# Last message pass of a graph network: loads in groups, a second issuing engine, and source sums read four tiles at a time

## The chip, the cores and the metric

One Trainium2 chip, one of its cores, one launch. The metric is the time of the device for one execution, in microseconds (us). Engines are called by their short names: PE multiplies matrices (PEld is its weight load), DVE, ACT and POOL work on rows, SP issues transfers and waits. A "q" behind a name is that engine's sequencer, the part that reads instructions, loads registers and issues transfers.

## The reference, cut to what matters

Four layers of a graph network run one after the other over 3125 nodes and 53125 edges, with 128 features for each node and each edge. Edges come sorted by their target node. Two places of the reference matter here: the sum of edge features by source node (first layer), and the message pass of the last layer.

```python
# first layer: both ends of an edge take its features
edge_aggr = edge_aggr.at[row].add(edge_attr).at[col].add(edge_attr)

# last layer
m_in = jnp.concatenate([x[row], x[col], edge_attr], axis=-1)
h = jax.nn.relu(m_in @ msg_w1 + msg_b1)
messages = h @ msg_w2 + msg_b2
summed = jax.ops.segment_sum(messages, col, num_segments=num_nodes)
...
u_in = jnp.concatenate([x, aggregated], axis=-1)
updated = jax.nn.relu(u_in @ upd_w1 + upd_b1) @ upd_w2 + upd_b2
```

## The kernel before, in words

**Sums by source, `sum_blocks` (lines 1211 to 1382).** An earlier stage has sorted the edges into tiles of 128 in DRAM (`rows_by_block`): first 138 tiles by superblock, which is a run of 241 source nodes (13 of them, with 12 or 10 tiles each), then 335 tiles by block of 128 source nodes (25 blocks, most with 13 or 14 tiles). A list `reads` says which tiles go into one load. SP loads them into a ring of `LB_IN` = 4 buffers, 3 tiles at a time in the first part (`LR2`), 4 or 5 in the second (`LR`). DVE compares the keys of one read with the node numbers (`where`, L1285) into a ring of as many one-hot buffers, PE multiplies tile by tile (L1370) and counts `nodes_summed`. SP waits for that count before it uses a row buffer again, and DVE before it uses a one-hot buffer again. In the first part POOL also copies the keys out of each read (L1263).

**Last pass, `sum_window_messages` (from line 2221).** The message of an edge starts from a row of `p_table` (source part), a row of `q_table` (target part, three bf16 pieces of a float32) and the edge's own features. 124 tiles' worth of edges, the first 62 pairs of tiles, go the way of `rows_by_block`: they come as 138 tiles sorted by source, and both table rows are picked by one-hot products on PE. The other 146 pairs (`HERE`; a pair is 256 edges) keep the order by target: POOL gathers their `p_table` rows (two indirect DMAs a pair, L2436), and a window of 24 nodes of `q_table` serves a whole pair.

The loop is a software pipeline over steps t. In step t PE turns tile t (L2683), multiplies tile t-2 (L2690 to L2694), sums tile t-4 (L2699); turns pair t-10 (L2648), multiplies pair t-12 (L2675, L2676), sums pair t-18 (L2654). ACT copies the turned tiles out of PSUM (L2578), and clips messages (L2580, L2588). DVE makes one-hots (windows L2457, L2449; tiles L2506 to L2509, every other step), adds gathered rows (L2474) and collects sums (L2488, L2498). Steps 0 to 9 have no pair, steps from 138 on no tile. From step 140 PE fills its slots with products that nobody reads (L430).

All loads of the pass but the gathers are issued by SP, in the order of its program:

- at the start: stores of `p_table`; then, four times in turn, the edge loads of four pairs (`edges`) and a store of `q_table` (L2380), until the ring holds 16 pairs; then tiles 0 to 5, each with its rows (L2357), the keys of two tiles at every other one (L2352), two pieces of `p_table` where a superblock starts (L2363, L2364) and its piece of `q_table` (`tile_window`, L2368). The last needs a node number, which SP reads from SBUF into a register first (`value_load`, L2287).
- in the loop, for m from 4 on: tile m+2 (`load_tile`), which waits until PE has turned the tiles up to three back; the pair window (`window`, L2344, with a register load at L2284); and the edge rows of pair m (L2339), with the targets of four pairs (`dst`, L2334) at every fourth. The edge rows wait for `made`, PE's count of multiplied pairs.

PE waits for tiles at L2683 and DVE at L2506, both on `tile_in`; PE waits for a pair's rows and window together on `slot_loaded`.

Of the kernel before, what the change touches and what calls it, by code (L numbers as in the profile page):

```python
# [94 lines left out]
LR = 5  # L95
LR2 = 3
LB_IN = 4
# [79 lines left out]
def build(nc, x, src, dst, ea, l0, l1, l2, l3, out):  # L177
    ctx = ExitStack()
    with ctx:
# [883 lines left out]
        hot_in_block = hot_space.take([P, LB_IN, LR2 * SBN])  # L1063
# [147 lines left out]
        def sum_blocks():  # L1211
# [4 lines left out]
            for s in range(NSB):  # L1216
                for j in range(0, cap2(s), LR2):
                    reads.append((s, base2(s) + j, min(LR2, cap2(s) - j), j == 0, j + LR2 >= cap2(s)))
            here = len(reads)
            for b in range(NB):  # L1220
                n = cap1(b)
                at = 0
                for k in ((3, 3) if n == 6 else (5, 4, 4) if n == 13 else (5, 5, 4)):
                    reads.append((NSB + b, base1(b) + at, k, at == 0, at + k == n))
                    at += k
# [6 lines left out]
            def hots_of(r):  # L1232
                u, row, k = reads[r][0:3]
                return hot_in_block[:, r % LB_IN, 0:k * width(u)].rearrange("p (k n) -> p k n", n=width(u))

            with nc.Block(no_gpsimd_drain=True) as block:
# [29 lines left out]
                def _(dve):  # L1266
# [11 lines left out]
                    def where(r):  # L1278
# [3 lines left out]
                        if r >= LB_IN:  # L1282
                            dve.wait_ge(nodes_summed.h, nodes_summed.at(r + 1 - LB_IN))
# [935 lines left out]
        tile_in = [signal(f"tile_in{r}", of_other_path=other) for r, other in enumerate((cnt_ready, tab_ready, table_out, None, None, None))]  # L2219
# [7 lines left out]
        def sum_window_messages():  # L2227
# [6 lines left out]
            ROWS2, KEYS2, HOTS2, PWINS = 6, 3, 3, 3  # L2234
# [23 lines left out]
            rows2 = table_space.take([P, ROWS2, KW])  # L2258
            keys2 = table_space.take([P, KEYS2, 2 * 2 * P], U8).rearrange("p r (j k e) -> p r j k e", j=2, k=2)
# [6 lines left out]
            hid_of = count_space.take([P, 1, NODES_AT])  # L2266
            hid_more = dst_space.take([P, 2, NODES_AT])
            q_win2 = dst_space.take([P, ROWS2, 3 * D], BF16).rearrange("p r (k f) -> p r k f", k=3)
            relued2 = dst_space.take([P, 4, D])

# [35 lines left out]
            def hid_at(k):  # L2306
                return hid_of[:, 0, :] if k % 3 == 0 else hid_more[:, k % 3 - 1, :]
# [12 lines left out]
            def starts(u):  # L2320
                return u == base2(superblock[u])

            def loads_until(u):
                return sum(32 + 16 * (v % 2 == 0) + 32 * starts(v) for v in range(u % ROWS2, u + 1, ROWS2))

            with nc.Block(no_gpsimd_drain=True) as block:
                @on(block.sync)
                def _(sp):
                    def edges(m):
                        n, q, h = PAIRS2 + m, m % RING, m // DG % (RING // DG)  # L2330
                        e = n * SLOT
                        if m % DG == 0:
                            w = min(E - e, DG * SLOT)
                            sp.dma_start(dst_of[:, h, 0:w], dst[e:e + w].partition_broadcast(3 * W)).then_inc(dst_in[h].h, 16)  # L2334
                        if m == HERE - 1:
                            sp.dma_start(rows[:, q, 0, :], ea[e:e + P, :]).then_inc(slot_loaded[q].h, 16)
                            sp.dma_start(rows[0:ELAST, q, 1, :], ea[e + P:E, :]).then_inc(slot_loaded[q].h, 16)
                        else:
                            sp.dma_start(rows[:, q, :, :], ea[e:e + SLOT, :].rearrange("(j p) w -> p j w", j=G)).then_inc(slot_loaded[q].h, 16)  # L2339

                    def window(m):
                        first = first_node(sp, m)
                        q = m % RING
                        sp.dma_start(q_win[:, q, :], q_table[bass.ds(first * 3, 3 * W), :]).then_inc(slot_loaded[q].h, 16)  # L2344

                    def load(m):
                        sp.wait_ge(made.h, made.at(m + (DG if m % DG == 0 else 1) - RING))
                        edges(m)
                        window(m)

                    def tile_keys(b):
                        sp.dma_start(keys2[:, b % KEYS2, :, :, :].rearrange("p j k e -> p (j k e)"),  # L2352
                                     keys_table[2 * b:2 * b + 2, :, :].rearrange("j k e -> (j k e)").partition_broadcast(P)).then_inc(tile_in[2 * b % ROWS2].h, 16)

                    def tile_rows(u):
                        r = u % ROWS2
                        sp.dma_start(rows2[:, r, :], rows_by_block[u * P:u * P + P, :]).then_inc(tile_in[r].h, 16)  # L2357
                        if u % 2 == 0:
                            tile_keys(u // 2)
                        if starts(u):  # L2360
# [5 lines left out]
                    def tile_window(u):  # L2366
                        first = first_of_tile(sp, u)
                        sp.dma_start(q_win2[:, u % ROWS2, :, :].rearrange("p k f -> p (k f)"),  # L2368
# [23 lines left out]
                    for m in range(DG):  # L2392
                        edges(m)
# [15 lines left out]
                    for m in range(4, HERE):  # L2409
# [5 lines left out]
                        if m >= RING:  # L2415
                            load(m)
# [629 lines left out]
```

## Time and profile before

| | |
|---|---|
| time, median of 3 runs | 1574.77 us (1573.09 to 1576.1) |
| the profiled execution | 1572.16 us, of which 1570.3 us are the span of the trace |
| sums by source | from 563 to 740 us of the span |
| last pass: steps 0 to 18, then 19 to 137 | 982 to 1041 us, 1041 to 1506 us |
| steps without tiles, last nodes, stores | 1506 to 1570.3 us |

The granted clock is that of PE: 1.00 is 2.4 GHz, 0.50 is 1.2 GHz. "Idle before" is the time in which an engine had nothing to do just before an instruction, with what ended it. Lines of SP are issues of transfers; how long a transfer takes to land is not in their time.

### The profile page before, as it was taken

The numbers are of one execution on the slowest core, as the hardware profiler recorded it, in microseconds if no ns is written. First come the engines' busy times: TensorE is split into PE (matmuls) and PEld (weight loads), VectorE is DVE, ScalarE is ACT, GpSimd is POOL, SyncE is SP. The second block draws the span as 40 slices with busy tenths as digits, with TensorE's granted clock in tenths as the row PEclk, the third lists the DMA queues.
The fourth block names the chain that finished last, engine by engine and source line by source line (L and its number), as shares of the span: only waits on it lengthen the run. The fifth ranks groups of instructions, "written<-read, shape, count | busy, mean of one in ns | idle before, by whom it ended". The sixth has DMA issues, their size and how long they took to land. (4 is left out here: it accounts for less than half of the span.)

```text
span 1570.3 us, 32614 instructions
## 1 busy us (share of the span) xinstructions
PE 1290.4 (82%) x9853; PEld 1017.1 (65%) x9854; DVE 948.4 (60%) x3095; ACT 561.7 (36%) x1522; POOL 721.8 (46%) x772
## 2 busy tenths in 40 slices
PE   6888888888888878888789989588877778777897
PEld 3555555555555556777469975477777778777786
DVE  6768777777878767655785454244444444444443
ACT  7545454544544479200331104122222222222222
POOL 4777777777777754100000005254545354445440
PEclk9999999999999999999899988788888898889898
DMA  7743334333333244775500008355555555555550
GB/s 218 235 147 107 101 107 140 103 105 103 103 110 102 71 112 115 200 224 171 44 1 2 1 1 234 87 137 141 154 143 144 134 157 143 150 144 155 142 136 24
DMA packets 246073, 190.33 MB, mean 121 GB/s; under 512 B 47274, under 2 KB 218785, under 8 KB 245761
## 3 DMA queue, kind: packets, MB, share of 16 engines
q1 hardware_dynamic: 223234, 141.29, 34.4%
q0 software_dynamic: 22656, 46.87, 10.2%
q8 instruction: 82, 1.34, 0.4%
q14 instruction: 101, 0.82, 0.2%
HBM read 144.16 MB, written 41.98 MB: 119 GB/s over the span
## 5 line engine op out<-in xcount | busy, mean ns | idle before, releaser
L2436 POOL DMA_INDIRECT between<-p_table,src_g x292 | 279.3, 957 | 608.4 <-DMA p_table<-n_nm 317.7
L854 POOL DMA_INDIRECT rows_by_block<-h_t,mean_bc x312 | 301.2, 965 | 114.1 <-issue 79.2
L430 PE MATMUL acc<-ones_b 128*128 128x512 bf16 x831 | 227.6, 393 | 24.3 <-PEq L1606 14.8
L2578 ACT ACTIVATE between<-acc 128x384 f32<-128x384 f32 (+2 forms) x156 | 72.6, 465 | 437.2 <-PE acc L2694 398.5
L1031 PE MATMUL acc<-n_nm 128*128 128x384 bf16 (+1 forms) x832 | 143.9, 296 | 86.0 <-DVE n_nm L916 84.9
L952 DVE TENSOR_TENSOR between<-between,acc 128x600 f32 x208 | 161.4, 776 | 66.1 <-issue 53.8
L1031 PEld LDWEIGHTS acc<-n_nm 128*128 128x128 bf16 x832 | 67.7, 98 | 164.5 <-DVE n_nm L916 133.0
L1370 PE MATMUL acc<-n_nm,h_t 128*128 128x128 f32 (+1 forms) x946 | 152.0, 314 | 20.6 <-DVE n_nm L1285 19.8
L1370 PEld LDWEIGHTS acc<-n_nm,h_t 128*128 128x128 f32 x946 | 130.9, 193 | 41.8 <-DVE n_nm L1285 36.1
L916 DVE TENSOR_SCALAR n_nm<-iota_w,agg_sum 128x600 bf16<-128x600 f16 x416 | 152.1, 406 | 0.0
L2683 PE MATMUL acc<-ident,n_nm 128*128 128x128 f32 x138 | 46.5, 337 | 119.6 <-DMA by_dst<-q_table 118.9
L875 ACT ACTIVATE away<-iota_b,agg_sum 128x128 bf16<-128x128 bf16 x416 | 140.8, 385 | 0.0
L2676 PE MATMUL acc<-w_msg,between 128*128 128x128 f32 x584 | 140.6, 326 | 0.0
L854 POOL DMA_INDIRECT rows_by_block<-agg_sum,mean_bc x104 | 99.9, 960 | 34.8 <-issue 25.8
L430 PEld LDWEIGHTS acc<-ones_b 128*128 128x128 bf16 x831 | 66.8, 99 | 75.5 <-issue 35.8
L886 ACT ACTIVATE bases<-acc 1x26 f32<-1x26 f32 x103 | 18.8, 182 | 261.8 <-DVE agg_sum L930 261.8
L2683 PEld LDWEIGHTS acc<-ident,n_nm 128*128 128x128 f32 x138 | 21.5, 156 | 136.3 <-DMA by_dst<-q_table 125.3
L878 ACT ACTIVATE n_nm<-away,ones 128x256 bf16<-128x256 bf16 x208 | 105.6, 508 | 6.8
L2488 DVE TENSOR_TENSOR agg_sum<-agg_sum,acc 128x24 f32 x146 | 25.9, 177 | 135.7 <-PE acc L2699 116.5
L2654 PEld LDWEIGHTS acc<-between 128*128 128x128 f32 x584 | 99.3, 214 | 3.5 <-DVE agg_sum L2488 2.1
L2676 PEld LDWEIGHTS acc<-w_msg,between 128*128 128x128 f32 x584 | 98.3, 211 | 4.7 <-issue 0.3
L2498 DVE TENSOR_TENSOR agg_sum<-agg_sum,acc 128x128 f32 x138 | 39.8, 288 | 97.2 <-DVE agg_sum L2488 71.6
(271 smaller groups left out, 2861.4 us busy)
## 6 DMA issues: line engine op xcount, KB each, us to landing
h_t<-in_edge_attr SPq DMA_DIRECT2D x78, 256.0 KB
between<-in_edge_attr SPq DMA_DIRECT2D x145, 128.0 KB
h_t<-rows_by_block SPq DMA_DIRECT2D x41, 325.0 KB, 3.4
by_dst<-q_table SPq DMA_DIRECT2D x138, 96.0 KB
between<-in_dst SPq DMA_DIRECT2D x36, 288.0 KB
n_nm<-rows_by_block SPq DMA_DIRECT2D x138, 65.0 KB
h_t<-rows_by_block SPq DMA_DIRECT2D x45, 195.0 KB, 2.6
h_t<-rows_by_block SPq DMA_DIRECT2D x31, 260.0 KB, 3.0
```

Of the source, the lines that this page charges most:

```text
L430: pe.matmul(acc[:, bank * BANK:(bank + 1) * BANK].rearrange("p (a n) -> p a n", n=P), ones_b[:, :], ones_b[:, :].rearrange("p (a n) -> p a ...
L854: pool.indirect_dma_start(rows_by_block, bass.IndirectOffsetOnAxis(ap=place_in_table[:, t:t + 1], axis=0), row_group(g)[:, j, :], None).th ...
L875: act.activation(away[:, h + j, :], iota_b[:, :], ACT.Abs, scale=-1.0, bias=lo_s[:, 2 * i + j:2 * i + j + 1])\
L878: act.activation(low_hot[:, h:h + 2, :], away[:, h:h + 2, :], ACT.Relu, scale=-1.0, bias=ones[:, 0:1]).then_inc(lows_made.h, 1)
L916: ins = dve.tensor_scalar(wide_hot[:, i % HOTB * 2 + j, :], iota_w[:, :], key_w[:, t:t + 1], None, ALU.is_equal)
L952: dve.tensor_tensor(between[:, :, bass.ds(first, W)], between[:, :, bass.ds(first, W)], acc[:, o:o + NB * WS].rearrange("p (b w) -> p b w" ...
L1031: pe.matmul(acc[:, to:to + (b1 - b0) * WS].rearrange("p (b w) -> p b w", w=WS)[:, :, 0:W], low_hot[:, h + j, :], wide_hot[:, h + j, b0 * W ...
L1370: last = pe.matmul(acc[:, o:o + w], rows_in_block[:, q, j, 0:D], hots[:, j, :], start=is_first and j == 0, stop=is_last and j == k - 1)
L2436: pool.indirect_dma_start(got[:, q, j * D:(j + 1) * D], None, p_table, bass.IndirectOffsetOnAxis(ap=src_g[:, n * G + j:n * G + j + 1], axi ...
L2578: ins = act.activation(turned[:, t % MR, c0:c1], acc[:, o + c0:o + c1], ACT.Copy)
L2654: return pe.matmul(acc[:, o:o + W], relued[:, m % MR, j, :], onehot[:, m % RING * G + j, :], start=j == 0, stop=j == G - 1)
L2676: last = pe.matmul(acc[:, o:o + P], turned[:, (m + OFF) % MR, j * P:(j + 1) * P], w_msg[:, 2, :], start=False, stop=True)
```

## The change

Sums by source: all reads have at most 4 tiles (`LR` = 4: superblocks of 12 tiles as 4, 4, 4, those of 10 as 4, 4, 2; blocks as 4, 3, 3, 3 or 4, 4, 3, 3). The ring of rows has 6 buffers, that of one-hots has 3 (`LB_HOT`).

Last pass: both rows and keys of two tiles come in one DMA each (a batch, four batches in the ring, so eight tiles where there were six), and a batch signals once for both tiles. The edge rows of four pairs come in one DMA, on the same signal as their targets. The pair windows after the first 16 are issued by ACT, at the end of its step, two pairs ahead of DVE. At the start the stores of `q_table` follow those of `p_table` directly, then come four batches of tiles, then the edge loads of 16 pairs.

```diff
-LR = 5
-LR2 = 3
-LB_IN = 4
+LR = 4
+LB_IN = 6
+LB_HOT = 3
...
-                for k in ((3, 3) if n == 6 else (5, 4, 4) if n == 13 else (5, 5, 4)):
+                for k in ((3, 3) if n == 6 else (4, 3, 3, 3) if n == 13 else (4, 4, 3, 3)):
...
-                        if r >= LB_IN:
-                            dve.wait_ge(nodes_summed.h, nodes_summed.at(r + 1 - LB_IN))
+                        if r >= LB_HOT:
+                            dve.wait_ge(nodes_summed.h, nodes_summed.at(r + 1 - LB_HOT))
...
-            ROWS2, KEYS2, HOTS2, PWINS = 6, 3, 3, 3
+            BATCHES2, HOTS2, PWINS = 4, 3, 3
...
-                    def load(m):
-                        sp.wait_ge(made.h, made.at(m + (DG if m % DG == 0 else 1) - RING))
-                        edges(m)
-                        window(m)
...
+                    def edges(k):
+                        m, h = k * DG, k % (RING // DG)
+                        e, q = (PAIRS2 + m) * SLOT, m % RING
+                        if k >= RING // DG:
+                            sp.wait_ge(made.h, made.at(m + DG - RING))
+                        w = min(E - e, DG * SLOT)
+                        sp.dma_start(dst_of[:, h, 0:w], dst[e:e + w].partition_broadcast(3 * W)).then_inc(dst_in[h].h, 16)
+                        if m + DG <= HERE:
+                            sp.dma_start(rows[:, q:q + DG, :, :], ea[e:e + DG * SLOT, :].rearrange("(s j p) w -> p s j w", s=DG, j=G)).then_inc(dst_in[h].h, 16)
...
+                    def tile_rows(b):
+                        u, r = 2 * b, b % BATCHES2
+                        sp.dma_start(rows2[:, 2 * r:2 * r + 2, :], rows_by_block[u * P:(u + 2) * P, :].rearrange("(j p) w -> p j w", j=2)).then_inc(tile_in[r].h, 16)
+                        sp.dma_start(keys2[:, r, :, :, :].rearrange("p j k e -> p (j k e)"),
+                                     keys_table[u:u + 2, :, :].rearrange("j k e -> (j k e)").partition_broadcast(P)).then_inc(tile_in[r].h, 16)
...
+                    def load_batch(b):
+                        sp.wait_ge(turn.h, turn.at(2 * b + 4 - 2 * BATCHES2))
+                        tile_rows(b)
+                        tile_windows(b)
...
-                    for m in range(DG):
-                        edges(m)
                     for k in range(0, BANKS, 2):
                         sp.wait_ge(far.h, far.at(min(k + 2, BANKS)))
                         store_q(4 * k, min(4 * k + 8, NB))
-                        for m in range((k // 2 + 1) * DG, min((k // 2 + 2) * DG, RING)):
-                            edges(m)
...
+                    for k in range(RING // DG):
+                        edges(k)
                     for m in range(4, HERE):
-                        if m + 2 < TILES_HERE:
-                            load_tile(m + 2)
+                        if m % 2 == 0 and BATCHES2 <= m // 2 + 1 < BATCHES:
+                            load_batch(m // 2 + 1)
                         if m < 4 + RING // 2:
-                            window(2 * (m - 4))
-                            window(2 * (m - 4) + 1)
-                        if m >= RING:
-                            load(m)
+                            window(sp, 2 * (m - 4))
+                            window(sp, 2 * (m - 4) + 1)
+                        if m >= RING and m % DG == 0:
+                            edges(m // DG)
...
@@ (ACT, end of its step t)
                         hide(t)
+                        if RING <= t + 2 < HERE:
+                            act.wait_ge(made.h, made.at(t + 3 - RING))
+                            window(act, t + 2)
...
@@ (PE, product of pair m)
                             pe.wait_ge(wins_ready.h, wins_ready.at(m + 1))
+                            pe.wait_ge(slot_loaded[q].h, slot_loaded[q].at(16 * (m // RING + 1)))
```

## Rows read from the trace of the kernel before

**Rows 1.** Busy time, clock and transfers by stretch: sums (two), start, steps, end.
```profile
core 0: us, PE busy (x) PEld busy (x) DVE busy (x) ACT busy (x) POOL busy (x), PEclk, DMA share, GB/s
563.00:638.00 75.00, 67.73 (x288) 53.19 (x285) 52.10 (x111) 74.21 (x51) 36.47 (x52) 0.95 0.53 125
638.00:740.00 102.00, 88.19 (x677) 79.48 (x676) 64.64 (x125) 1.47 (x3) 0.00 (x0) 1.00 0.75 216
978.00:1041.00 63.00, 39.32 (x276) 35.29 (x274) 22.00 (x75) 10.96 (x39) 22.70 (x25) 0.76 0.42 103
1041.00:1506.00 465.00, 366.49 (x2863) 345.82 (x2864) 209.61 (x754) 115.62 (x359) 224.70 (x237) 0.86 0.56 146
1506.00:1570.30 64.30, 54.75 (x416) 45.66 (x415) 29.23 (x103) 19.43 (x56) 13.20 (x14) 0.90 0.25 64
```

**Rows 2.** Waits from 1041 to 1506 us: who, for whom, total, times, longest.
```profile
PEld acc L2683 <- DMA by_dst<-q_table: 109.6, 57, 6.1
PE acc L2683 <- DMA by_dst<-q_table: 95.9, 53, 5.9
...
DVE agg_sum L2498 <- DVE agg_sum L2488: 68.4, 112, 1.0
```

**Rows 3.** SP's own waits from 1041 to 1506 us, same columns, all of them.
```profile
SPq L2339 <- PE acc L2676: 3.1, 8, 0.7
SPq L2357 <- PE acc L2694: 1.5, 5, 0.4
SPq L2334 <- PE acc L2676: 0.7, 2, 0.5
```

**Rows 4.** Timeline of SP, four steps: start us, duration us, line, transfer.
```profile
1320.55 0.36 SPq L2344 DMA_DIRECT2D between<-q_table  x1
1320.96 0.34 SPq L2357 DMA_DIRECT2D n_nm<-rows_by_block  x1
1322.24 0.35 SPq L2368 DMA_DIRECT2D by_dst<-q_table  x1
1322.63 0.44 SPq L2339 DMA_DIRECT2D between<-in_edge_attr  x1
1323.83 0.37 SPq L2344 DMA_DIRECT2D between<-q_table  x1
...
1335.35 0.37 SPq L2344 DMA_DIRECT2D between<-q_table  x1
```

**Rows 5.** Turns of tiles from 1041 us on: durations in ns, first and last start.
```profile
L2683 PE MATMUL acc<-ident,n_nm x119: 272/328/476, 1041.0 to 1506.2; 128*128 128x128 f32 x119
```

**Rows 6.** Timeline of PE: two turns of tiles in steps without a wait.
```profile
1202.31 0.27 PE L2683 MATMUL acc<-ident,n_nm 128*128 128x128 f32 x1
...
1204.78 0.27 PE L2683 MATMUL acc<-ident,n_nm 128*128 128x128 f32 x1
```

**Rows 7.** Timeline of ACT in one of these steps.
```profile
1203.51 0.49 ACT L2578 ACTIVATE between<-acc 128x384 f32<-128x384 f32 x1 [1.51 <-PE acc L2694]
...
1204.05 0.42 ACT L2588 ACTIVATE between<-between 128x256 f32<-128x256 f32 x1
```

**Rows 8.** POOL's gathers, 1041 to 1506 us: busy us, mean ns, idle before.
```profile
L2436 POOL DMA_INDIRECT between<-p_table,src_g x237 | 224.9, 949 | 237.6 <-DVE between L2474 180.0 <-issue 57.6
```

**Rows 9.** Timeline of PE: turn of tile 128, which starts a superblock.
```profile
1472.86 0.47 PE L2683 MATMUL acc<-ident,n_nm 128*128 128x128 f32 x1 [4.73 <-DMA by_dst<-q_table]
```

**Rows 10.** Timeline of DVE: the last pieces of `q_table` are made.
```profile
961.27 0.88 DVE L2538 TENSOR_TENSOR between<-by_dst,between 128x512 bf16<-128x512 f32 x2
```

**Rows 11.** Chain that ended last: the last store of `q_table`, start and length.
```profile
971.30 6.35 DMA q_table<-between
```

**Rows 12.** Sums by source, 563 to 740 us: the wait of DVE.
```profile
DVE n_nm L1285 <- DMA h_t<-rows_by_block: 57.0, 82, 2.9
```

**Rows 13.** Issues of the targets in the whole trace: ns, shortest, median, longest.
```profile
L2334 SPq DMA_DIRECT2D between<-in_dst x37: 304/430/3037, 950.8 to 1522.8; - x37
```

## What the change was predicted to do

> **What bounds the kernel now.** I began with the stretches [rows 1]. The longest is the one from 1041 to 1506 us, and it is the only one where no engine is near its limit: PE has work in 366 of 465 us, DVE in 210, ACT in 116, POOL in 225, transfers fill 0.56 of their engines, and PE's clock is granted at 0.86. So something feeds it too slowly. The waits come next [rows 2]: PE sits before the turn of a tile for 95.9 us, released by a load of the tile pass each time (109.6 us in the weight load's lane, the same waits seen there). That is nearly all of its 98.5 idle us, 0.81 a step over 118 steps. A wait for a load is either a load that takes long or one that is issued late. SP's own waits decide [rows 3]: 3.1 + 1.5 + 0.7 = 5.3 us in 465. SP, which issues every load here, almost never waits, so it is late because its queue is full of work. Its timeline shows the work [rows 4]: one round of four steps lasts 1335.35 - 1320.55 = 14.8 us, 3.7 us a step, and a superblock's start adds to it. Turns of tiles come (1506.2 - 1041.0) / 118 = 3.94 us apart [rows 5]; where PE has all it needs, 2.47 us apart [rows 6]. So a step is 2.47 of work, 0.81 of waiting and 0.66 that the work takes longer, mostly at the lower clock level after a wait. The bound is SP's queue.
>
> **The last pass: SP's work.** Costs from start to start in [rows 4], gaps between issues included: a tile's rows 0.38 (1320.96 + 0.34 and a gap of 0.04), a tile's window with its register load 1320.96 + 0.34 to 1322.24 + 0.35 = 1.29, the edge rows of a pair 0.48, a pair's window with its register load 1322.63 + 0.44 to 1323.83 + 0.37 = 1.13, targets and keys about 0.47 each (0.43 median for the targets [rows 13]). Four steps now: 4 x (0.38 + 1.29 + 0.48 + 1.13) + 2 x 0.47 + 0.47 = 14.5, against 14.8 seen. After: 2 loads of rows, 2 of keys, 4 windows of tiles, 1 of targets, 1 of edge rows: 0.76 + 0.94 + 5.16 + 0.47 + 0.48 = 7.8 us, 1.95 a step; the two pieces of p_table at a superblock's start, some 0.8 us in 10 to 12 steps, make it about 2.0. A larger DMA may be issued at the same price or slower: the targets, the largest of these, took 0.30 to 3.04 us [rows 13]. At 3.04 for both DMAs of four pairs SP would need 7.8 + 5.1 = 12.9 us, 3.2 a step; I take the median, since the long ones are few in the median's row.
>
> **What is late next.** PE needs 2.47 a step [rows 6]. POOL issues two gathers a step, each 0.949 plus some 0.3 until the next, 2.5 [rows 8], but starts 16 pairs ahead, so over the pass it needs less than that a step. DVE is busy 209.61 / 118 = 1.78 and loses 68.4 / 118 = 0.58 more to the register load between its two collects [rows 1, 2]: 2.36. ACT takes 1204.05 + 0.42 - 1203.51 = 0.96 from the tile's copy to the end of its last clip [rows 7]; the moved window adds a register load and an issue, no row shows them on ACT, and SP's 1.13 is the nearest price: 2.09. If ACT's sequencer loads the register while the arithmetic runs, it is less, down to nothing; 0.96 + 3.04 + 0.8 = 4.8 is the other end, were each issue as long as the longest of [rows 13]. I take 2.09, which PE covers. Behind ACT's new wait stands the next step's copy, for which PE waits; but it waits for a pair multiplied two PE steps earlier, so it should pass at once. Transfers would fill 0.56 x 3.94 / 2.70 = 0.82 of their engines, against 0.75 in the second part of the sums, which ran like that for 102 us [rows 1].
>
> So PE's 2.47 is the floor of the step. Five things within half a microsecond of each other don't overlap perfectly, five chunks of the last layer's update are worked in between, and a superblock's start, where PE now waits 4.73 us [rows 9], may still cost some. Bounds: 2.47 if all is hidden, 2.94 if transfers stop at a share of 0.75 (0.56 x 3.94 / 0.75). I take **2.70**, half way, and PE's clock at or near 1.00 since its waits are what drops it: 118 x (3.94 - 2.70) = **146 us**. Each 0.1 us of the step is 12 us.
>
> Two notes beside this. The Trainium skill ("DMA: Bandwidth & Descriptors", Issuing engines are not separate DMA queues) says that DMAs of all issuers share the same 16 engines, and that a second issuer saves only the sequencer's time, usually small beside the transfer. By that the moved windows give nothing and the step stays with the transfers; here the sequencer's time is 3.7 of 3.94 us and the transfers are at 0.56 [rows 1, 4], so the trace speaks against applying it. The Trainium skill ("Perfetto Trace Analysis", DMA Instruction — HWDGE (DVE, Sync)) also says that an issue first waits for a generator that sequencers share; ACT's would then be up to one issue of SP longer, 2.09 + 0.44, about 2.5 us a step and so level with PE's floor. No run here shows it, as only SP issues such loads.
>
> **The look-ahead.** At every fourth m SP now waits until PE has multiplied the pair of step m-1, then issues targets and edge rows (0.95), then at m+2 the batch m+4, m+5: 0.38 + 0.47 + 2 x 1.29 = 3.4, and DVE needs it at step m+4, some four steps later. With a landing of up to 6.1 (the longest wait in [rows 2]) that is 10.5 us of 4 x 2.70 = 10.8. It just fits, and PE's own need of the one-hots comes two steps later. That DVE now waits for the windows of both tiles of a batch costs the 1.29 that is in the 3.4.
>
> **The start.** The last piece of q_table is made at 961.27 + 0.88 = 962.15 [rows 10], but its store is issued at 971.30 and has landed at 977.65 [rows 11], behind the edge loads. Without them it lands at about 962.3 + 6.35 = 968.6, 9 us earlier. Not all of it is kept: the edge loads come later in the same queue, ahead of tiles 8 and up, and 16 pair windows are still SP's. Bounds 0 and 9; I take **5 us**.
>
> **Sums by source.** PE has work in 67.73 of 75 us of the first part and in 88.19 of 102 in the second [rows 1]; what it lacks, 7.3 + 13.8 = 21.1 us, goes with DVE's wait for loads, 57.0 us in 82 pieces [rows 12]. Now 4 x 3 = 12 tiles fit the ring in the first part and about 4 x 4.5 = 18 in the second, after it 24 and about 20. Two more buffers hide the loads of the first part. In the second transfers run at a share of 0.75, which leaves less. There are 137 reads for 126; at 0.4 us of SP for each that is 4 us of a queue that is not full. Three one-hot buffers for four still let DVE run two reads ahead. Bounds: 4 us lost, or 40 gained, if DVE's wait goes and half-clock stretches with it. I take **20 us**.
>
> **Sum.** 146 + 5 + 20 = 171 us less than the profiled execution's 1572.16: 1401. The median of the runs is 2.6 above that execution, so 1404.
>
> **Rivals.**
> (a) Loads still land too late, as bursts: 800 KB of edges and targets at once, 3.7 us at the 216 GB/s of the second sums [rows 1], sit in front of the next batch. 0.95 + 3.4 + 6.1 and part of the 3.7, over four steps, is 2.6 to 3.5; at 3.2 a step the pass gains 87 us: 1463. For it: tile loads land late even now, with a half-used link. Against it: the ring is eight tiles, not six.
> (b) SP's queue is not the bound, so the pass stays as it is, and only sums and start gain: 1550. Against it stands [rows 3].
> (c) Slower: ACT's issue blocks the copies behind it. ACT's step is 0.96 + 0.76 for the register load + the issue; it loses once the step passes 3.94 + 25 / 118 = 4.15, that is, if the issue takes over 2.4 us. The targets' longest, 3.04, gives 4.76: 118 x 0.82 - 25 = 72 us more, 1647. Against it: 0.37 us for the same DMA on SP [rows 4].
> (d) PE's clock stays at 0.86: 2.47 / 0.86 = 2.87, 1424.
>
> **How the numbers follow.** Forecast (2.47 to 2.94 a step) with (d) in it: 0.76; (a) 0.13; (b) 0.06; (c) 0.05. The forecast's own range is 1404 - 27 - 18 to 1404 + 28 + 14, about 1360 to 1446. The range reaches into (a), to 3.2 a step: 1360 to 1465. A measurement of this kernel tells about 0.2% from no change. Faster: 0.76 + 0.13 + 0.05 of (b) = 0.94; same 0.01; slower 0.05.
>
> **What would show it.** Right: turns of tiles 2.5 to 2.9 us apart, PE's wait at L2683 nearly gone, SP waiting on PE for over 100 us where it waited 5.3, ACT with issues of about 0.4 us, PE's clock near 1.00 in the pass, transfers above 200 GB/s. Sums shorter in both parts, q_table stored by about 969 us. Wrong: SP still without waits (its issues grew); PE's long waits on copies of ACT (c); DVE's wait for batches still there while SP waits (a).

## The result and the profile after

The changed kernel takes 1388.4 us (median; 1381.0 to 1394.3) beside 1574.2 of the kernel before on the same chip: a ratio of 0.883, 95% interval 0.880 to 0.885, 186 us less. The forecast was 1404. Its profiled execution took 1398.06 us, its span 1396.2, so 174.1 us less than the span before. Busy time, clock and transfers by stretch (sums in two parts, start, steps 19 to 137, end), the answer to [rows 1]:

```profile
core 0: us, PE busy (x) PEld busy (x) DVE busy (x) ACT busy (x) POOL busy (x), PEclk, DMA share, GB/s
563.00:618.00 55.00, 55.00 (x263) 49.10 (x262) 46.16 (x72) 54.42 (x37) 16.98 (x39) 0.97 0.69 161
618.00:712.40 94.40, 87.87 (x701) 82.57 (x699) 70.61 (x172) 20.74 (x17) 0.22 (x1) 1.00 0.80 237
960.00:1025.50 65.50, 36.37 (x275) 34.35 (x274) 19.70 (x67) 10.85 (x39) 22.07 (x25) 0.74 0.58 143
1025.50:1331.90 306.40, 300.40 (x2866) 294.18 (x2865) 208.56 (x754) 115.62 (x359) 224.60 (x237) 1.00 0.86 221
1331.90:1396.20 64.30, 55.30 (x415) 46.29 (x413) 28.89 (x103) 19.44 (x56) 14.10 (x15) 0.89 0.24 61
```

The fourth line is the result: 306.4 us where there were 465, and PE, which had work in 366 of those, has it in 300 of 306, at the full clock. The same work takes 66 us less of PE's time, mostly because its granted clock is 1.00 where it was 0.86 (366 x 0.86 = 315, 51 of the 66). The turns of tiles, as in [rows 5]:

```profile
L2685 PE MATMUL acc<-ident,n_nm x119: 272/273/329, 1025.5 to 1331.9; 128*128 128x128 f32 x119
```

The waits from 1026 to 1332 us, as in [rows 2], and SP's own, as in [rows 3]:

```profile
PEld acc L2685 <- DMA by_dst<-q_table: 5.6, 9, 1.0
...
PE acc L2685 <- DMA by_dst<-q_table: 3.3, 7, 0.8
```

```profile
SPq L2344 <- PE acc L2678: 42.9, 22, 6.4
SPq L2354 <- PE acc L2696: 3.4, 9, 0.6
```

118 turns in 306.4 us are 2.597 us each; the median distance is 2.47. Of the 15 us between the two, 6 are five steps of 3.67 us in which PE also works a chunk of the last layer's update. PE's 95.9 us of waiting are 3.3, and SP now waits for PE, 46.3 us. Stage by stage, from the first and last start of a line in either trace:

| stage | before | after | gain | forecast |
|---|---|---|---|---|
| sums by source (L1370, first to last) | 173.3 | 145.6 | 27.7 | 20 |
| sums' end to the last piece of q_table | 222.9 | 231.9 | -9.0 | 0 |
| that piece to the turn of tile 19 | 78.9 | 81.5 | -2.6 | 5 |
| turns of tiles 19 to 137 | 465.1 | 306.4 | 158.7 | 146 |
| all after that | 64.2 | 64.3 | -0.1 | 0 |

With 0.6 lost before the sums these make the 174.1. Three things had to be found out: whether it is really SP's queue that the steps were freed from (and by which of three parts of the change), why the start lost, and what the 9 us in an untouched stretch are.

### The profile page after: what moved, and what is told of

Its sections match the earlier page's. It is cut to its first block and busy times, and to the rows that moved or that the text cites. A ratio compares the mean times of both kernels' runs of the same rounds, so it can differ in the third digit from the quotient of the medians.

```text
span 1396.2 us, 32591 instructions
## 1 busy us (share of the span) xinstructions
PE 1216.9 (87%) x9853; PEld 971.4 (70%) x9854; DVE 948.9 (68%) x3106; ACT 561.9 (40%) x1522; POOL 703.0 (50%) x759
## 5 line engine op out<-in xcount | busy, mean ns | idle before, releaser
L854 POOL DMA_INDIRECT rows_by_block<-h_t,mean_bc x312 | 301.1, 965 | 115.9 <-issue 78.9
L430 PE MATMUL acc<-ones_b 128*128 128x512 bf16 x831 | 228.1, 394 | 25.7 <-PEq L1606 15.8
L1370 PE MATMUL acc<-n_nm,h_t 128*128 128x128 f32 (+1 forms) x946 | 138.5, 305 | 6.5 <-DVE n_nm L1285 6.0
L1370 PEld LDWEIGHTS acc<-n_nm,h_t 128*128 128x128 f32 x946 | 129.9, 191 | 15.3 <-DVE n_nm L1285 10.2
L2678 PE MATMUL acc<-w_msg,between 128*128 128x128 f32 x584 | 128.4, 302 | 0.0
L854 POOL DMA_INDIRECT rows_by_block<-agg_sum,mean_bc x104 | 99.9, 960 | 32.5 <-issue 25.8
L2655 PEld LDWEIGHTS acc<-between 128*128 128x128 f32 x584 | 89.0, 194 | 2.7 <-issue 1.1
L2678 PEld LDWEIGHTS acc<-w_msg,between 128*128 128x128 f32 x584 | 88.5, 191 | 3.1
L2655 PE MATMUL acc<-between 128*128 128x24 f32 x584 | 88.5, 233 | 1.2 <-ACT between L2585 1.0
L1037 PE MATMUL acc<-agg_sum,h_t 128*128 128x24 f32 x624 | 86.1, 256 | 0.0
L1037 PEld LDWEIGHTS acc<-agg_sum,h_t 128*128 128x128 f32 x624 | 84.1, 196 | 0.1
```

What stands on the lines that cost most here:

```text
L430: pe.matmul(acc[:, bank * BANK:(bank + 1) * BANK].rearrange("p (a n) -> p a n", n=P), ones_b[:, :], ones_b[:, :].rearrange("p (a n) -> p a ...
L854: pool.indirect_dma_start(rows_by_block, bass.IndirectOffsetOnAxis(ap=place_in_table[:, t:t + 1], axis=0), row_group(g)[:, j, :], None).th ...
L1037: pe.matmul(acc[:, o2:o2 + W], row_group(g)[:, c + j, 0:D], win_hot[:, v + j, :], start=j == 0, stop=j == 1)
L1370: last = pe.matmul(acc[:, o:o + w], rows_in_block[:, q, j, 0:D], hots[:, j, :], start=is_first and j == 0, stop=is_last and j == k - 1)
L2655: return pe.matmul(acc[:, o:o + W], relued[:, m % MR, j, :], onehot[:, m % RING * G + j, :], start=j == 0, stop=j == G - 1)
L2678: last = pe.matmul(acc[:, o:o + P], turned[:, (m + OFF) % MR, j * P:(j + 1) * P], w_msg[:, 2, :], start=False, stop=True)
```

## The experiments

Every ratio is to the kernel before, run on the same chip, with its 95% interval; that kernel's own median lay between 1571.9 and 1574.5 us in these sets of runs, so differences of 2 or 3 us between sets say nothing. "A step" is the mean distance of the turns of tiles 19 to 137 in the profiled execution.

### The changed kernel once more

No edit.

> The changed kernel itself, once more. What is asked: is the stretch between the sums and the last pass, which the change does not touch, really longer (231.7 us in the profile of the changed kernel, 222.6 before, with PE's clock granted at 0.50 from 778 to 798 us), or is that one execution's? If the change causes it, 231 to 232 us and the low clock at the same place again; if not, about 222 to 224 us. The time: 1388 us either way, the ratio to the kernel before 0.883.

1391.0 us, ratio 0.883 (0.880 to 0.886); a step 2.611. The untouched stretch took 228.1, between the two answers, so this run alone decides nothing. All kernels here share that code, and its length in their traces was 222.9 and 225.2 with the old sums, and with the new ones 223.7, 225.1, 225.3, 225.3, 225.8, 228.1, 228.1, 229.2, 230.2, 231.9 (the changed kernel) and, with four row buffers, 232.7. The same twenty us after the sums' end, 70 to 90 us on, in the changed kernel and then in the one with windows on SP (below), columns as above:

```profile
782.10:792.10 10.00, 10.00 (x51) 9.93 (x50) 6.33 (x23) 4.16 (x10) 0.00 (x0) 0.50 0.01 2
792.10:802.10 10.00, 10.00 (x82) 9.89 (x81) 7.91 (x16) 3.88 (x11) 0.00 (x0) 0.70 0.00 0
```

```profile
775.00:785.00 10.00, 9.17 (x86) 8.26 (x85) 9.52 (x32) 6.86 (x19) 0.00 (x0) 1.00 0.01 2
785.00:795.00 10.00, 10.00 (x124) 10.00 (x122) 6.43 (x16) 0.66 (x3) 0.00 (x0) 1.00 0.01 2
```

Just before, PE had work in 4.7 of 10 us in both. In the second execution the granted clock is 1.00 again (2.4 GHz) some 4 us after PE resumes work, in the first it stays at 0.50 (1.2 GHz) for 19 us, until 798. With the same sums the same code spans 223.7 to 231.9 us, so most of the 9 us belong to the execution. That the new sums add 2 or 3 of them is not excluded: there are only two traces with the old sums, and the ten with the new ones average 227.3. Without the 9 us the stages give 183, close to the 186 of the medians.

### Windows on ACT alone

The kernel before, one part of the change added, at the end of ACT's step:

```diff
-                        edges(m)
-                        window(m)
+                        edges(m)
...
+                        if RING <= t + 2 < HERE:
+                            act.wait_ge(made.h, made.at(t + 3 - RING))
+                            window(act, t + 2)
...
```

> The kernel before, with one part of the change alone: the loop's pair windows are asked for by ACT; no loads are grouped, the start and the sums are as before. Theory (SP's queue is the bound): SP's work in four steps falls from 14.5 to 14.5 - 4 x 1.13 = 10.0 us, 2.5 a step, with the pieces of the source table 2.6; turns of tiles 2.6 to 2.9 us apart where they were 3.94, 125 to 155 us gained, 1420 to 1450 us. Rival one (loads and their size are the bound, so that the grouping matters): little, 3.6 to 3.9 a step, 1530 to 1570 us. Rival two (six tiles of look-ahead are too few, whoever issues): 3.0 to 3.5 a step, 1465 to 1520 us.

1453.8 us, ratio 0.923 (0.921 to 0.926); a step 2.917, just above the theory's range and below both rivals'. From one edit that leaves every load's bytes as they are and only changes who asks for the windows come 121 of the 159 us. Its stretch of steps, and SP's own waits in it:

```profile
1042.00:1386.20 344.20, 317.59 (x2865) 307.16 (x2866) 207.60 (x754) 115.62 (x359) 224.01 (x236) 0.96 0.77 197
```

```profile
SPq L2356 <- PE acc L2696: 7.6, 19, 0.9
SPq L2339 <- PE acc L2678: 5.5, 7, 1.4
SPq L2344 <- PE acc L2678: 3.8, 10, 0.6
```

SP waits 16.9 of 344.2 us, so its work is (344.2 - 16.9) / 118 = 2.77 a step where I had 2.57: still the bound.

### The grouping without ACT

The changed kernel, windows given back to SP:

```diff
-                        if m >= RING and m % DG == 0:
-                            edges(m // DG)
+                        if m >= RING:
+                            if m % DG == 0:
+                                edges(m // DG)
+                            sp.wait_ge(made.h, made.at(m + 1 - RING))
+                            window(sp, m)
...
```

> The changed kernel with the loop's pair windows given back to SP; all the grouping stays. Theory (SP's queue is the bound): SP's work is 7.8 + 4 x 1.13 = 12.3 us in four steps, 3.1 a step, with the pieces of the source table 3.2; turns 3.1 to 3.3 us apart where the change has 2.60, 60 to 80 us slower than the changed kernel, 1450 to 1470 us, and SP again without waits. Rival (the grouping alone does it, ACT's part is small): 2.6 to 2.7 a step, 1390 to 1400 us.

1484.4 us, ratio 0.942 (0.939 to 0.946); a step 3.405, again just above the theory's range. Its steps and SP's waits:

```profile
1012.00:1413.80 401.80, 343.54 (x2866) 330.19 (x2865) 209.74 (x754) 115.49 (x359) 225.07 (x237) 0.89 0.65 168
```

```profile
SPq L2284 <- PE acc L2678: 4.1, 15, 0.5
SPq L2354 <- PE acc L2696: 2.8, 8, 0.5
SPq L2344 <- PE acc L2678: 2.4, 6, 0.6
```

SP waits 9.3 us of 401.8: its work is 3.33 a step (budget 3.2). Grouping and ring alone bring 63 us, ACT alone 121, together 159. The sum, 184, would be a step of 2.38, below the 2.47 that PE needs, so PE's floor cuts off the rest.

### A shallower ring, and single loads

The changed kernel with three batches, and the changed kernel with the ring of eight but a DMA for each tile's rows and each pair's edge rows:

```diff
-            BATCHES2, HOTS2, PWINS = 4, 3, 3
+            BATCHES2, HOTS2, PWINS = 3, 3, 3
```

> The changed kernel with a ring of three batches, six tiles as before the change, where it has four. Theory (the look-ahead of eight tiles just covers issue and landing, 10.5 of 10.8 us): with two tiles less, 2 x 2.6 us are gone from the cover, so each batch comes late by up to 5 us in two steps: 3.2 to 5 a step, 70 us or more lost, 1460 us or more, with DVE and PE waiting for the batches. Rival (the cover is far longer than I worked out): 2.6 a step and 1388 us as with four.

```diff
...
-                            sp.dma_start(rows[:, q:q + DG, :, :], ea[e:e + DG * SLOT, :].rearrange("(s j p) w -> p s j w", s=DG, j=G)).then_inc(dst_in[h].h, 16)
+                            for i in range(DG):
+                                sp.dma_start(rows[:, q + i, :, :], ea[e + i * SLOT:e + (i + 1) * SLOT, :].rearrange("(j p) w -> p j w", j=G)).then_inc(dst_in[h].h, 16)
...
-                        sp.dma_start(rows2[:, 2 * r:2 * r + 2, :], rows_by_block[u * P:(u + 2) * P, :].rearrange("(j p) w -> p j w", j=2)).then_inc(tile_in[r].h, 16)
+                        for j in range(2):
+                            sp.dma_start(rows2[:, 2 * r + j, :], rows_by_block[(u + j) * P:(u + j + 1) * P, :]).then_inc(tile_in[r].h, 16)
```

> The changed kernel with its ring of eight tiles and its windows on ACT, but every tile's rows and every pair's edge rows are asked for by a DMA of their own again. It tells the grouping from the deeper ring: with windows on ACT alone (six tiles, single loads) a step took 2.92 us, with everything but the eighth and seventh tile (three batches) 3.03. SP waits 46 of 306 us in the changed kernel, so its work is 2.21 a step; single loads add (2 x 0.38 + 3 x 0.48) / 4 = 0.55. Theory (SP's queue is still near enough to bound): 2.76 and a little more, 2.7 to 2.9 a step, 12 to 35 us slower than the changed kernel, SP without waits. Rival (the eight tiles carry what the windows on ACT left, the grouping is worth nothing): 2.60 to 2.65 a step, within 6 us of the changed kernel.

Three batches: 1439.9 us, ratio 0.914 (0.911 to 0.917), a step 3.03. Single loads: 1436.3 us, ratio 0.910 (0.905 to 0.915), a step 2.922. SP's own waits in the steps, three batches first:

```profile
SPq L2354 <- PE acc L2696: 104.1, 49, 7.0
SPq L2344 <- PE acc L2678: 2.9, 3, 2.4
```

```profile
SPq L2344 <- PE acc L2680: 12.4, 7, 3.4
SPq L2356 <- PE acc L2698: 5.5, 12, 1.9
```

Two bounds can be told apart by this one wait. With three batches SP is free for 107 us (L2354 is the batch's rows, held until PE has turned the tiles of the slot), and loads are late all the same, as PE's wait in the steps shows (3.3 us in the changed kernel): the ring is too short.

```profile
PE acc L2685 <- DMA by_dst<-q_table: 32.9, 21, 3.3
```

But it cost 51 us in the steps, less than the 70 or more that I expected, so the cover was less tight than worked out. With single loads SP is full again, 17.9 us of waits, and its work is 2.77 a step, as with windows on ACT alone; the step lies just above the theory's 2.7 to 2.9, and the time 48 us above the changed kernel's, where 12 to 35 were expected. With windows on ACT alone the step was 2.917 with six tiles, here it is 2.922 with eight: with SP's queue full, the deeper ring brought nothing to be seen. So the grouping pays through SP's queue. That the deeper ring is needed because grouped loads come in bursts is how I read the two runs; they do not show it by themselves.

### PE's own work, and what is next

The changed kernel with one of three pieces of a target row multiplied, then with the other two not loaded either:

```diff
-                        for k in range(3):
+                        for k in range(1):
```

> The changed kernel with one of the three pieces of a target row multiplied for a tile; it leaves out the products with the other two pieces. PE has two products of 128 columns less a tile. Theory (PE's own work is what a step of 2.47 us consists of): turns of tiles come 0.1 to 0.12 us earlier each, 2.35 to 2.37 us in the undisturbed steps, 12 to 14 us less, 1374 to 1377 us. Rival (POOL's two gathers, 2 x (0.949 + 0.3) = 2.5 us, or DVE's 2.36, set the step once loads are in time): stays at 2.47, 1386 to 1390 us.

```diff
-                            sp.dma_start(q_win2[:, 2 * r + j, :, :].rearrange("p k f -> p (k f)"),
-                                         q_table[bass.ds(first * 3, 3 * P), :].rearrange("(p k) f -> p (k f)", k=3)).then_inc(tile_in[r].h, 16)
+                            sp.dma_start(q_win2[:, 2 * r + j, 0, :],
+                                         q_table[bass.ds(first * 3, 3 * P), :].rearrange("(p k) f -> p k f", k=3)[:, 0, :]).then_inc(tile_in[r].h, 16)
```

> As the run with one piece of a target row multiplied for a tile (it leaves out the products with the other two), and the two pieces that are not multiplied are not loaded for the tiles either: 65 KB less in a step of some 576 KB (2.573 us at 224 GB/s). In that run the undisturbed steps took 2.36 us, but the mean fell from 2.597 only to 2.573, with loads of batches late by up to 2.2 us at transfers of 0.89 of their engines. Theory (transfers are the next bound, right behind PE): the late loads go, mean 2.42 to 2.48, 10 to 18 us gained on that run's steps. Rival (the long steps are late issues of SP, not transfers): mean 2.55 to 2.58, as in that run.

One piece: 1383.2 us, ratio 0.879 (0.875 to 0.882). The median distance of turns fell to 2.36, as PE's share of the work would have it, so POOL and DVE don't set it; but the mean is 2.573, only 2.8 us less over the 118 steps: the short steps are paid back in longer ones, with PE waiting up to 2.2 us for a batch. The time lies between the theory's 1374 to 1377 and the rival's 1386 to 1390. Without the two pieces' bytes: 1383.4 us, ratio 0.880 (0.876 to 0.884), a mean of 2.545, just below the rival's range and far from the theory's 2.42 to 2.48. Transfers fall from a share of 0.89 to 0.82, and the long steps stay, so my theory that the transfers' share is next fell. One of the two longest, before tile 128, in PE's timeline (start, duration, what it waited for) and SP's ahead of it:

```profile
1285.67 0.27 PE L2685 MATMUL acc<-ident,n_nm 128*128 128x128 f32 x1
1289.90 0.33 PE L2685 MATMUL acc<-ident,n_nm 128*128 128x128 f32 x1 [1.71 <-DMA by_dst<-q_table]
```

```profile
1274.73 1.45 SPq L2367 DMA_DIRECT2D by_dst<-q_table  x2
1278.09 0.37 SPq L2344 DMA_DIRECT2D between<-in_dst  x1
1278.50 0.40 SPq L2346 DMA_DIRECT2D between<-in_edge_attr  x1
1278.94 0.58 SPq L2354 DMA_DIRECT2D n_nm<-rows_by_block  x1
...
1281.86 4.07 SPq L2367 DMA_DIRECT2D by_dst<-q_table  x2
```

After 1276.2 SP does nothing until 1278.09: the next targets (L2344) wait for PE's count of multiplied pairs, and the batch stands behind them in the same queue. Then its rows, keys and two pieces of the source table follow the 800 KB of targets and edges, and the two window issues take 4.07 us instead of 1.45. The longest step, 4.95 us before tile 48, has the same order: 1.9 us without an issue of SP, targets and edges, the batch, and 4.06 us for its two windows. So I take what is next to be the order in SP's queue. It is not shown: the burst of 800 KB itself may be what delays the issues, and a batch ahead of the edges was not tried.

### Sums: four row buffers

```diff
-LB_IN = 6
+LB_IN = 4
```

> The changed kernel with four row buffers in the sums by source where it has six; reads stay at four tiles and the one-hot buffers at three. 16 tiles fit the ring, where the kernel before had 12 in the first part and about 18 in the second. Theory (the depth of the ring is what gained 27 us): in the second part all 7 to 9 us go and somewhat more, in the first half of the 18 to 20 us: 15 to 22 us slower than the changed kernel, 1403 to 1410 us, DVE's wait for loads back to 40 us or more from 18.7. Rival (fewer and larger reads in the first part are what gained, not the depth): 0 to 5 us slower, 1388 to 1393 us.

1424.4 us, ratio 0.905 (0.901 to 0.908), 36 us slower than the changed kernel: the sums take 175.3 us, 29.7 more, and all of their gain and 2 us more are gone. Start and steps take 2.9 and 4.5 us longer in this execution, which the edit does not explain. DVE's wait for loads is back at 59.0 us. DVE's comparisons tell the parts (first and last start of L1285, in the second part and in the first), in the changed kernel, then with four buffers:

```profile
L1285 DVE TENSOR_TENSOR n_nm<-iota,h_t x98: 513/559/694, 620.7 to 710.8; 128x384 f32<-128x384 f32 x57, 128x512 f32<-128x512 f32 x41
L1285 DVE TENSOR_TENSOR n_nm<-iota_w,h_t x39: 625/1162/1166, 563.3 to 619.5; 128x964 f32<-128x964 f16 x30, 128x482 f32<-128x482 f16 x9
```

```profile
L1285 DVE TENSOR_TENSOR n_nm<-iota,h_t x98: 523/559/694, 622.9 to 737.8; 128x384 f32<-128x384 f32 x57, 128x512 f32<-128x512 f32 x41
L1285 DVE TENSOR_TENSOR n_nm<-iota_w,h_t x39: 628/1161/1165, 560.8 to 621.4; 128x964 f32<-128x964 f16 x30, 128x482 f32<-128x482 f16 x9
```

Before, the 52 comparisons of the first part began at 563.5, the 74 of the second went from 638.0 to 737.9. The first part lasts from its first start to the second part's first:

| | tiles in the ring | first part, us | tiles in the ring | second part, us |
|---|---|---|---|---|
| before | 4 x 138/52 = 10.6 | 74.5 | 4 x 335/74 = 18.1 | 99.9 |
| four buffers | 4 x 138/39 = 14.2 | 62.1 | 4 x 335/98 = 13.7 | 114.9 |
| after | 6 x 138/39 = 21.2 | 57.4 | 6 x 335/98 = 20.5 | 90.1 |

Within each part, more tiles in the ring go with a shorter time. Tiles in the ring times us per tile, the time in which the ring goes round once, is 5.7 and 6.4 us in the first part (before, four buffers) and 5.4, 4.7 and 5.5 in the second: nearer to each other than the depths, but not one constant. Only after, in the first part, it is 8.8: there PE has work in 55.0 of 55.0 us, and depth has nothing more to give.

What the two extra buffers are worth is shown, as four and six buffers have the same reads: 24.8 us in the second part, 4.7 in the first. My theory had the second too low, as I had not counted that reads of at most four tiles leave 13.7 in four buffers there, fewer than before, and the first, 9 to 10 us, too high. The first part's other 12.4 us came with four buffers and larger reads, 39 where there were 52. Whether it is the tiles in the ring or the number of reads that gained them, as the rival says, no run tells apart.

### The start

SP's last issues ahead of batch 4, then PE's turns of tiles 7 and 8, in the changed kernel:

```profile
966.22 2.71 SPq L2344 DMA_DIRECT2D between<-in_dst  x1
968.98 0.58 SPq L2346 DMA_DIRECT2D between<-in_edge_attr  x1
969.60 3.41 SPq L2344 DMA_DIRECT2D between<-in_dst  x1
...
974.36 7.78 SPq L2333 DMA_DIRECT2D between<-q_table  x4
982.18 0.40 SPq L2354 DMA_DIRECT2D n_nm<-rows_by_block  x1
```

```profile
967.50 0.27 PE L2685 MATMUL acc<-ident,n_nm 128*128 128x128 f32 x1
987.26 0.45 PE L2685 MATMUL acc<-ident,n_nm 128*128 128x128 f32 x1 [18.37 <-DMA by_dst<-q_table]
```

The rows of batch 4 (982.18) are issued when PE has been out of tiles for 13 us: ahead of them stand eight edge DMAs and four pair windows, single issues of which stretch from 0.4 to 3.4 us while the transfers in front of them run (0.79 of their engines during the first long one, 966.2 to 969 us). Three variants move them. First, the first 16 windows go to ACT, two in each of steps 0 to 7 (at the end of its step):

```diff
-                        if m < 4 + RING // 2:
-                            window(sp, 2 * (m - 4))
-                            window(sp, 2 * (m - 4) + 1)
...
+                        if t < RING // 2:
+                            window(act, 2 * t)
+                            window(act, 2 * t + 1)
```

> The changed kernel, but the first 16 pair windows are asked for by ACT, two in each of steps 0 to 7, instead of by SP between the batches 4 to 8. Theory (in the start SP's queue holds back batch 4, for which PE waits 19.8 us before tile 8, then 5.9 before tile 10 and 9.5 before tile 12): sixteen windows of 1.13 us or more, 18 us, leave SP's queue; the wait before tile 8 stays nearly as it is (eight edge loads lie before it), those before tiles 10 and 12, 15.5 us, mostly go: 10 to 15 us gained, 1373 to 1378 us. Rival (landings, not issues, hold the start: 16 pairs of edges at once fill the transfer engines): less than 4 us, 1384 to 1389 us.

Second, besides, the edges come in four pieces:

```diff
-                    for k in range(RING // DG):
-                        edges(k)
+                    edges(0)
...
+                        if m in (6, 8, 10):
+                            edges(m // 2 - 2)
```

> As the run with the first windows on ACT, and besides only the edge loads of the first four pairs come before the loop; those of the other twelve follow one group at a time behind batches 4, 5 and 6. Theory (eight large edge loads, 964 to 973 us, two of them issued in 2.7 and 3.4 us behind a full queue, and then 3.7 to 7.8 us behind them for a window, sit before batch 4): batch 4 is issued 8 to 15 us earlier, the wait of 19.8 us before tile 8 falls to 5 to 10, another 10 to 15 us gained: 1360 to 1368 us. Rival (what holds tile 8 is the landing of the edges' bytes, which still have to come): 1372 to 1378 us, the same as with the windows on ACT alone.

Third, as the second, with one window in each of steps 0 to 15 (`if t < RING: window(act, t)`):

> As the run with the edge loads spread, but ACT asks for one of the first 16 pair windows in each of steps 0 to 15 instead of two in each of steps 0 to 7. There, steps 3 to 10 came 2.98 us apart, with PE waiting for the copy of ACT, behind whose two issues it stands. Theory (ACT's sequencer holds those steps): with one issue less, 1.3 us or more less each, steps 3 to 9 come 1.3 to 2 us apart, 6 to 12 us gained, 1354 to 1360 us. Rival (loads of batches 4 and later come late as soon as the steps are faster): the wait moves to tile 8 or 10, 0 to 4 us gained, 1362 to 1367 us.

| | time, ratio | last piece of q_table to turn 19 | tile 0 to 7 | tile 7 to 8 |
|---|---|---|---|---|
| after | 1388.4, 0.883 (0.880 to 0.885) | 81.5 | 7.4 | 19.8 |
| windows on ACT | 1373.8, 0.873 (0.870 to 0.877) | 65.2 | 15.8 | 12.5 |
| and edges spread | 1365.6, 0.868 (0.866 to 0.871) | 57.9 | 15.7 | 3.0 |
| one window a step | 1373.3, 0.871 (0.868 to 0.874) | 62.5 | 8.3 | 5.2 |

The windows gain 16 us in that stretch, just above what was expected. They do so behind tile 8: from tile 0 to tile 8 it takes 27.2 us in the changed kernel and 28.3 with windows on ACT, from there to tile 19 38.2 and 23.5. The spread edges gain 7, less than expected, and before tile 8 (18.7 us). The second variant is the fastest kernel of this study. ACT's timeline in the first variant shows the price:

```profile
948.63 2.06 ACTq L2333 DMA_DIRECT2D between<-q_table  x2
950.74 0.28 ACT L2572 ACTIVATE between<-acc 128x128 f32<-128x128 f32 x1 [2.72 <-issue]
...
951.63 2.00 ACTq L2333 DMA_DIRECT2D between<-q_table  x2
```

Two windows are 2 us of ACT's sequencer, the copy for which PE waits stands behind them, and a step takes 3 us: the mechanism of rival (c), with two windows instead of one. The third variant takes that away (1.5 us a step), and the long steps move, as its rival said, to tiles 8, 10 and 12 (5.2, 4.6 and 5.9 us after the turn before), with transfers at 0.92 of their engines from 956 to 968 us. From tile 0 to tile 19 it takes 46.3 us, the second variant 44.4, and the intervals of the two ratios overlap: nothing is gained.

## Why the prediction was right, and where it was not

**The steps: right in kind, 12.7 us too small.** Forecast 2.70, measured 2.597, with the floor at the 2.47 that was read from the trace. SP's queue was the bound: four kernels in which SP waits under 20 us (before, windows on SP, windows on ACT alone, single loads) have steps of 3.94, 3.41, 2.92 and 2.92 us, which follow the work counted for SP ahead of each run, 3.7 (read from [rows 4]), 3.2, 2.6 and 2.76. From the rows of the kernel before, SP's work comes out 0.1 to 0.2 short (2.0 forecast, (306.4 - 46.3) / 118 = 2.20 measured; 2.57 and 2.77; 3.2 and 3.33). The same issues are longer where transfers are fuller: the rows of a batch take 0.40 and 0.38 us of SP at the median with windows on SP and with three batches (transfers at 0.65 and 0.74 of their engines), 0.58 in the changed kernel (0.86). That the fuller transfers are the cause is not shown by itself.

SP's waiting for PE, forecast at over 100 us, came to 46.3. The forecast's own figures, 118 x (2.70 - 2.0) = 83, do not give over 100; the shorter step takes 12 more off, the dearer issues 24.

Rival (b) is out; (a) is what the three batches show, not the change; (d) is out, with the clock at 1.00.

**ACT: mis-sized.** I took 2.09 a step, with SP's register load in it. One step of ACT's timeline, from copy to copy:

```profile
1239.37 0.49 ACT L2575 ACTIVATE between<-acc 128x384 f32<-128x384 f32 x1 [2.03 <-PE acc L2696]
...
1239.91 0.42 ACT L2585 ACTIVATE between<-between 128x256 f32<-128x256 f32 x1
1240.31 0.56 ACTq L2333 DMA_DIRECT2D between<-q_table  x1
1241.84 0.49 ACT L2575 ACTIVATE between<-acc 128x384 f32<-128x384 f32 x1 [1.51 <-PE acc L2696]
```

The issue ends 1240.31 + 0.56 - 1239.37 = 1.50 us after the copy's start: the register load runs while the activations do, the lower case of my bounds. The issue itself is dearer than the 0.37 on SP, 0.55 (547 to 596 ns in 118 issues). No issue in the steps came near the 2.4 us from which (c) would have decided, nor did ACT's work come to the 2.5 us a step of the prediction's second note.

**The note on issuers.** By the Trainium skill ("DMA: Bandwidth & Descriptors", Issuing engines are not separate DMA queues) a second issuer saves only the sequencer's time, usually small beside the transfer. The saving is just that here, and it is not small: the same transfers, asked for by ACT, are 121 us.

**The start: the step failed.** I forecast 5 us for the earlier table store. The store did come earlier, its last issue 0.2 us after the piece is made where it was 9. Tile 0 was turned 16.1 us after the piece where it was 20.1, and tiles 0 to 7 took 7.4 us where they took 13.9. But I named the edge loads "ahead of tiles 8 and up" and the 16 pair windows that "are still SP's", and gave them 4 of the 9 us. From tile 7 to tile 8 it took 19.8 us where it had taken 4.7, and the stage lost 2.6. I had the rows for it: 16 x 1.13 = 18 us for the windows [rows 4], and 3.04 us for the longest issue of targets [rows 13], which I set aside for the steps and didn't put into the start.

**The sums: mis-sized, 27.7 for 20.** Depth is what the run with four buffers shows for the second part, and for 4.7 of the first part's 17.1 us; the rest may be the fewer reads. The second part gained 9.8 us, where I had left little to it on account of transfers at 0.75. They went to 0.80 and 237 GB/s, above every rate of [rows 1]. DVE's wait for loads is 18.7 us where it was 57.0 [rows 12].

**The look-ahead: too pessimistic.** I had it just fit, 10.5 of 10.8 us; two tiles less cost 0.43 us a step, not the whole shortfall.

The misses of the sum, 12.7 + 7.7 - 7.6, make 12.8 more gained than forecast; that the start's miss cancels a third of the other two is luck. The profiled execution gave 9.0 and 0.6 of it back in untouched stretches, and so lies 3 us below the 1401 of the sum; the median, 1388, lies 16 below the 1404. The ends of the forecast's own range, -18 and +14 for start and sums, are not worked out there: the bounds given for the two add up to -24 and +29, 1353 to 1461. The 1388 lies inside either.

## What to carry to other kernels

Before asking how long transfers take, look at whether the issuing engine ever waits. Where the consumer waits for loads and their issuer never waits, suspect the issuer, whatever the transfer share says; its time divided by its steps is the price of a step, and one issue moved elsewhere tests it. Here moving one issue a step to an idle sequencer brought more than grouping the loads (121 us and 63), and what was queued behind it had the slack. A deeper ring is to be judged by where the issuer waits: for slots, as with three batches, or not at all. And any load moved back in a queue must be priced against the first consumer of what stands behind it.

## What the runs showed of the hardware that was not expected

- The same DMA with a register address takes 0.55 us of ACT's sequencer and 0.37 of SP's, and the register load ahead of it ran beside ACT's activations.
- An issue is not a constant: in the changed kernel the targets' took 0.37 us at the median and up to 3.41 in the start, behind other large loads; with one piece of the target row loaded, two window issues and the register load between them took 1.45 or 4.07 us.
- After the same half-idle stretch and with the same code, PE's clock was back at 1.00 some 4 us after PE resumed work in one execution (windows on SP) and 19 us after in another (the changed kernel, 779 to 798 us): PE's time in the whole stretch was 198.5 and 205.9 us.
